# The last pair of batches worked in four parts, one per PSUM bank and batch, in a fused attention kernel

### What is the reference?

```python
def _gat_attention(self_feat, cond_adj, label_bias, Wq, bq, Wk, bk, Wout, bout):
    kv = self_feat[:, :20]                                   # ng = 20 keys
    qh = (self_feat @ Wq.T + bq).reshape(B, N, H, dh)
    kh = (kv @ Wk.T + bk).reshape(B, ng, H, dh)
    aff = jnp.einsum('bnhd,bmhd->bnhm', qh, kh) * (1.0 / np.sqrt(dh))
    aff = jnp.where(cond_adj[:, :, None, :] > 0, aff, NEG) + label_bias[:, :, None, :]
    w = jax.nn.softmax(aff, axis=-1)
    out_t = jnp.einsum('bnhm,bmf->bnhf', w, kv)
    return (jnp.einsum('bnhf,hgf->bnhg', out_t, Wout) + bout.reshape(H, F // H)).reshape(B, N, F)

self_feat = concat(v, q_exp) @ W_self.T + b_self             # q_exp: cond, 0 where a row of v sums to 0
output = self_feat + _gat_attention(d=0) + _gat_attention(d=1)   # two directions, own weights and adjacency
return v + relu(output)
```

### Which lines change?

Batches 30 and 31, the last two, are worked as four parts: part k is batch 2 + k % 2 of the last group and bank k // 2, that is half of the head pairs. The last eight query units are put in the order of the banks, the scores of bank 0 of both batches are issued after query unit 12 (counted from 0 to 15), those of bank 1 after the last one. Every step from the turn to the result and its store is made once for each part, with half of the columns. The results of batches 26 to 29 go from VectorE to ScalarE (clamp) and Pool. x and the output lie in DRAM with the four feature blocks in the order of the banks (0, 2, 1, 3), so a part's half of them is in one piece; x for the last two batches is loaded into the buffer that had held raw x.

```diff
@@ -159,7 +160,9 @@
         MAIN += [("query", G - 1, o) for o in range(2, 4)]
         MAIN += [("heads", G - 2, 1)] + [("query", G - 1, o) for o in range(4, 10)] + [("heads", G - 2, 2)]
         MAIN += [("query", G - 1, o) for o in range(10, 12)] + [("heads", G - 2, 3)]
-        MAIN += [("query", G - 1, o) for o in range(12, 16)] + [("heads", G - 1, b) for b in range(GB)]
+        MAIN += [("query", G - 1, o) for o in range(12, 16)] + [("heads", G - 1, 0), ("heads", G - 1, 1)]
+        MAIN += [("part", G - 1, k) for k in range(4)]
+        BY_BANK = [hp for f in range(2) for hp in range(HP) if hp // 2 % 2 == f]
 
...
+            if half == 1:
+                hp = BY_BANK[hp]
             return hp, slice(half * TOK // 2, (half + 1) * TOK // 2)
...
+            if kind == "part":
+                return sf_added, PARTS + o + 1
...
+        s_last = adj_b[:].bitcast(F32).rearrange("p (a m) -> p a m", m=32)
+
+        x_last = [x_raw[:, k].rearrange("p c t -> p (c t)")[:, 0:FC * N].rearrange("p (c n) -> p c n", c=FC) for k in range(2)]
+
+        def part_of(k):
+            return 2 + k % 2, k // 2
+
+        def part_s(k):
+            b, f = part_of(k)
+            whole = s[(G * GB - 2) % 3][:] if b == 2 else s_last
+            return whole[:, f * HP // 2 * NB:(f + 1) * HP // 2 * NB]
+
+        def part_red(k):
+            b, f = part_of(k)
+            whole = t_red[(G * GB - 2) % 3] if b == 2 else count
+            return whole[:, f * HP // 2 * NB:(f + 1) * HP // 2 * NB]
+
+        def part_w(k):
+            b, f = part_of(k)
+            return w[b % 2][:, f * HP // 2 * NB:(f + 1) * HP // 2 * NB]
...
+
+            def store_part(k):
+                b, f = part_of(k)
+                sp.wait_ge(result_last, k + 1)
+                sp.dma_start(out[(G - 1) * GB + b, :, 2 * f:2 * f + 2], x_last[b % 2][:, 2 * f:2 * f + 2]
+                             ).then_inc(stored[b % 2], 16)
...
+                if n == G:
+                    sp.wait_ge(x_split, 2 * G)
+                    sp.wait_ge(x_paired, 2 * G)
+                    for k in range(2):
+                        sp.dma_start(x_last[k], xT[PARTS + k]).then_inc(last_full[k], 16)
                 store(g, 0)
-                load_res(g, 2)
+                if n < G:
+                    load_res(g, 2)
...
-                store(g, 2)
-            store(G - 1, 3)
+                if n < G:
+                    store(g, 2)
+            for k in range(4):
+                store_part(k)
...
+                mm.then_inc(pv_done, 1)
+
+            def scores_part(f):
+                g = G - 1
+                pe.wait_ge(q_kept, (g + 1) * HP + (f + 1) * HP // 2)
+                pe.wait_ge(s_done, PARTS)
+                for r in range(4):
+                    hp = r // 2 * 4 + f * 2 + r % 2
+                    for k in range(2):
+                        i = PARTS + k
+                        for j in range(4):
+                            to = (j ^ flip(hp, k)) * MP
+                            mm = nc.tensor.matmul(
+                                aff[k][to:to + M, f, r * N:(r + 1) * N], kT[j * MP:(j + 1) * MP, hp, i * M:(i + 1) * M],
+                                qT[j * MP:(j + 1) * MP, hp, (2 + k) * N:(3 + k) * N], start=True, stop=True)
+                mm.then_inc(aff_done, 2)
+
+            def attend_part(k):
+                b, f = part_of(k)
+                g = G - 1
+                own = fresh(("part", g, k))
+                pe.wait_ge(wt_done, PARTS + k + 1)
+                for hp in BY_BANK[f * HP // 2:(f + 1) * HP // 2]:
+                    for e in range(2):
+                        rows, to = slice((e ^ f) * 2 * MP, ((e ^ f) + 1) * 2 * MP), (hp % 2 * 2 + e) * DH
+                        mm = nc.tensor.matmul(own[to:to + DH, hp // 4 * N:(hp // 4 + 1) * N], v_bd[g % 2][rows, b, hp, :],
+                                              wT[b % 2][rows, head_slot(hp), :], start=True, stop=True)
...
             queries(n, HP + 2)
             queries(n, HP + 3)
             attend(g, 3)
-            for o in range(HP + 4, 2 * HP):
+            queries(n, HP + 4)
+            scores_part(0)
+            for o in range(HP + 5, 2 * HP):
                 queries(n, o)
-            scores(n, 2)
             attend(n, 0)
+            scores_part(1)
             attend(n, 1)
-            attend(n, 2)
-            attend(n, 3)
+            for k in range(4):
+                attend_part(k)
 
...
+
+            def exponent_part(k):
+                act.wait_ge(s_shifted, PARTS + k + 1)
+                nc.scalar.activation(part_s(k)[:, :, 0:M], part_s(k)[:, :, 0:M], ACT.Exp).then_inc(s_exped, 1)
...
             query_out(n, 4)
             exponent(g, 3)
             clamp(g, 1)
-            for o in range(5, HP + 4):
+            for o in range(5, HP + 3):
                 query_out(n, o)
+            clamp(g, 2)
+            query_out(n, HP + 3)
             exponent(n, 0)
+            query_out(n, HP + 4)
             exponent(n, 1)
-            for o in range(HP + 4, 2 * HP):
+            clamp(g, 3)
+            for o in range(HP + 5, 2 * HP):
                 query_out(n, o)
-            exponent(n, 2)
-            exponent(n, 3)
+            exponent_part(0)
+            exponent_part(1)
+            clamp(n, 0)
+            clamp(n, 1)
+            exponent_part(2)
+            exponent_part(3)
 
...
+            def turn_part(k):
+                b, f = part_of(k)
+                dve.wait_ge(aff_done, PARTS + 2 * (f + 1))
+                if b == 2:
+                    dve.wait_ge(w_done, PARTS - 2)
+                else:
+                    dve.wait_ge(adj_step, G * 2 * 5)
+                nc.vector.transpose(part_s(k).rearrange("p a m -> p (a m)"), aff[b % 2][:, f]).then_inc(s_done, 1)
+
+            def top_part(k):
+                dve.wait_ge(s_added, PARTS + k + 1)
+                nc.vector.tensor_reduce(part_red(k), part_s(k)[:, :, 0:M], AX_X, ALU.max).then_inc(s_maxed, 1)
+
+            def total_part(k):
+                dve.wait_ge(s_exped, PARTS + k + 1)
+                nc.vector.tensor_reduce(part_red(k), part_s(k)[:, :, 0:M], AX_X, ALU.add).then_inc(s_summed, 1)
+
+            def invert_part(k):
+                dve.wait_ge(s_summed, PARTS + k + 1)
+                nc.vector.reciprocal(part_red(k), part_red(k)).then_inc(s_inverted, 1)
+
+            def turn_weights_part(k):
+                b, f = part_of(k)
+                dve.wait_ge(w_done, PARTS + k + 1)
+                dve.wait_ge(pv_done, (G - 1) * GB + b - 1)
+                nc.vector.transpose(wT[b % 2][:, f * HP // 2:(f + 1) * HP // 2].rearrange("p h n -> p (h n)"),
+                                    part_w(k).rearrange("p a m -> p (a m)")).then_inc(wt_done, 1)
+
+            def add_heads_part(k):
+                b, f = part_of(k)
+                dve.wait_ge(pv_done, PARTS + k + 1)
+                own = sf[(G - 1) % 2][:, :, b, :].rearrange("p (c q) n -> p q c n", q=2)[:, f]
+                nc.vector.tensor_tensor(own, main_bank(("part", G - 1, k))[:, 0:2 * N].rearrange("p (c n) -> p c n", c=2), own,
+                                        ALU.add).then_inc(sf_added, 1)
+
+            def result_part(k):
+                b, f = part_of(k)
+                dve.wait_ge(sf_added, PARTS + k + 1)
+                dve.wait_ge(last_full[b % 2], 16)
+                slot = x_last[b % 2][:, 2 * f:2 * f + 2]
+                own = sf[(G - 1) % 2][:, :, b, :].rearrange("p (c q) n -> p q c n", q=2)[:, f]
+                nc.vector.scalar_tensor_tensor(out=slot, in0=own, scalar=0.0, in1=slot, op0=ALU.max, op1=ALU.add
+                                               ).then_inc(result_last, 1)
...
             turn_scores(n, 1)
             add_heads(g, 2)
             top(n, 0)
-            result(g, 2)
             top(n, 1)
             add_heads(g, 3)
             total(n, 0)
-            result(g, 3)
             invert(n, 0)
             total(n, 1)
             invert(n, 1)
+            turn_part(0)
+            turn_part(1)
             turn_weights(n, 0)
             turn_weights(n, 1)
-            turn_scores(n, 2)
-            turn_scores(n, 3)
+            top_part(0)
+            top_part(1)
             add_heads(n, 0)
-            top(n, 2)
-            result(n, 0)
-            top(n, 3)
+            turn_part(2)
+            turn_part(3)
+            total_part(0)
+            invert_part(0)
+            total_part(1)
+            invert_part(1)
             add_heads(n, 1)
-            result(n, 1)
-            total(n, 2)
-            invert(n, 2)
-            total(n, 3)
-            invert(n, 3)
-            turn_weights(n, 2)
-            turn_weights(n, 3)
-            add_heads(n, 2)
-            result(n, 2)
-            add_heads(n, 3)
-            result(n, 3)
+            top_part(2)
+            top_part(3)
+            turn_weights_part(0)
+            turn_weights_part(1)
+            total_part(2)
+            invert_part(2)
```

(89 more changed lines are left out.)

### What did one profiled run look like?

How to read it: one execution, slowest core, us unless ns; L and a number is a source line. 1 busy time by engine, 2 the same in 40 slices (tenths; PEclk the granted TensorE clock), 3 DMA queues, 4 the chain that set the end, 5 groups by cost and what they waited for, 6 DMA issues and landing times.

```text
span 423.9 us, 11237 instructions
## 1 busy us (share of the span) xinstructions
PE 403.8 (95%) x4820; PEld 337.9 (80%) x4820; DVE 290.9 (69%) x394; ACT 186.3 (44%) x298; POOL 260.4 (61%) x205
## 2 busy tenths in 40 slices
PE   8999999999999999999999999999999999989922
PEld 7799988887888779777877787788778777879921
DVE  2675337219047886888588768958895888686986
ACT  4448293353345434542553364346334542543410
POOL 5361038302446975795779569947995793665752
PEclk9999999999999999999999999999999999999985
DMA  7870295530430345134614460453155211402213
GB/s 240 297 236 2 86 320 157 175 122 0 122 97 2 92 119 164 46 91 122 182 25 134 109 176 25 119 156 121 29 147 172 71 51 50 149 4 100 92 43 118
DMA packets 36112, 48.36 MB, mean 114 GB/s; under 512 B 8792, under 2 KB 21080, under 8 KB 36064
## 3 DMA queue, kind: packets, MB, share of 16 engines
q1 hardware_dynamic: 36064, 47.66, 37.1%
HBM read 35.32 MB, written 11.01 MB: 109 GB/s over the span
## 4 chain that ended last, share of the span: by engine, by line
PE 92%; POOL 3%; DVE 1%; issue 1%; DMA 1%; ACT 0%; SPq 0%; POOLq 0%
PE psum L361 27%; PE psum L362 25%; PE psum L363 25%; PE psum L490 7%; PE psum L509 5%; PE psum L459 1%; PE psum L448 1%; POOL kv_lo L1042 1%; DMA xk_raw<-in_xkT_dram 1%; PE psum L411 1%; POOL s L1051 1%; POOL s L1059 1%; POOL xk_lo L1075 1%; POOL w L1068 0%; DVE s L838 0%
## 5 line engine op out<-in xcount | busy, mean ns | idle before, releaser
L361 PE MATMUL psum<-sf_hi,wq_hi 128*128 128x512 f32 (+1 forms) x288 | 108.8, 378 | 1.1 <-DVE sf_lo L827 1.1
L362 PE MATMUL psum<-sf_lo,wq_hi 128*128 128x512 f32 (+1 forms) x288 | 105.5, 366 | 0.0
L363 PE MATMUL psum<-sf_hi,wq_lo 128*128 128x512 f32 (+1 forms) x288 | 105.3, 365 | 0.0
L653 ACT ACTIVATE qT<-psum,bq_c 128x512 f32<-128x512 f32 (+1 forms) x72 | 45.8, 639 | 87.8 <-PE psum L363 87.4
L1008 POOL TENSOR_TENSOR x_lo<-x_raw,x_hi 128x864 fp32r<-128x864 f32 x16 | 38.9, 2432 | 46.2 <-ACT x_hi L610 46.2
L361 PEld LDWEIGHTS psum<-sf_hi,wq_hi 128*128 128x128 f32 x288 | 54.2, 188 | 16.1 <-issue 5.0
L363 PEld LDWEIGHTS psum<-sf_hi,wq_lo 128*128 128x128 f32 x288 | 54.3, 189 | 9.1
L838 DVE STREAM_TRANSPOSE s<-psum 128x1024 f32<-128x1024 f32 x32 | 39.1, 1227 | 31.9 <-PE psum L490 31.9
L362 PEld LDWEIGHTS psum<-sf_lo,wq_hi 128*128 128x128 f32 x288 | 54.3, 189 | 7.8
L1068 POOL TENSOR_TENSOR w<-s,t_red 128x640 f32<-128x640 f32 x32 | 40.7, 1275 | 26.9 <-DVE t_red L854 26.9
L1051 POOL TENSOR_TENSOR s<-s,comb 128x640 f32<-128x640 f32 x32 | 49.7, 1555 | 8.9 <-DVE s L838 8.6
(11 more groups left out here) (90 smaller groups left out, 755.2 us busy)
## 6 DMA issues: line engine op xcount, KB each, us to landing
x_res<-in_xT_dram SPq DMA_DIRECT2D x32, 256.0 KB, 2.6
out_dram<-x_res SPq DMA_DIRECT2D x32, 256.0 KB, 3.0
x_raw<-in_xrT_dram SPq DMA_DIRECT2D x16, 432.0 KB, 4.1
adj_a<-in_adj_dram SPq DMA_DIRECT2D x8, 440.0 KB, 4.2
adj_b<-in_adj_dram SPq DMA_DIRECT2D x8, 440.0 KB, 4.2
v_dram<-v_out SPq DMA_DIRECT2D x20, 128.0 KB, 2.6
v_bd<-v_dram SPq DMA_DIRECT2D x32, 80.0 KB
stage<-in_WkT_dram SPq DMA_DIRECT2D x8, 256.0 KB, 5.4
```

The lines of the kernel that those rows point to most:

```text
L361: nc.tensor.matmul(ps, a_hi(c), b_hi(c), start=(c == 0), stop=False)
L362: nc.tensor.matmul(ps, a_hi(c), b_lo(c), start=False, stop=False)
L363: mm = nc.tensor.matmul(ps, a_lo(c), b_hi(c), start=False, stop=(close and c == FC - 1))
L653: nc.scalar.activation(qT[:, hp, toks], main_bank(("query", g, o))[:, 0:toks.stop - toks.start], ACT.Identity, bias=bq_c[:, hp:hp + 1]).th ...
```

### What were the times without the change?

| | |
|---|---|
| time, median of 3 runs | 425.86 us (425.66 to 428.42) |
| profiled execution, its own time | 425.75 us |
| profiled execution, span | 423.9 us |
| TensorE matmul busy | 403.8 us (95%) |
| VectorE busy | 290.9 us (69%) |
| Pool busy | 260.4 us (61%) |
| ScalarE busy | 186.3 us (44%) |
| granted TensorE clock, 396 to 403.1 us | 1.00 |
| granted TensorE clock, 403.1 to 412 us | 0.84 |
| granted TensorE clock, 412 to 424 us | 0.50 |

### What was predicted before the run?

After TensorE's last queries, the last two batches' chain of waits was taken as the tail. A 4.3 us gain less 0.4 us gave 425.9 - 3.9 = 422.0 us, 8 times in 10 between 420.2 and 424.6 us.

### Did it help?

The kernel now needs 0.86% less time.

The changed kernel takes 422.0 us (median of 6 runs, 421.2 to 424.2) where the kernel before takes 425.93 us (6 runs beside it, 425.61 to 428.61): a ratio of 0.9914, 95% interval 0.9892 to 0.9937. The profiled execution took 422.14 us with a span of 420.4 us, 3.5 us shorter than before.

The account below looks back on a forecast made before the run.

Parts of the forecast that it names:

- The early half of the scores: In the final stretch, about half of the 2.38 us turn, 3.02 us addition and 2.49 us normalising leaves, filling gaps.
- Moving results from VectorE to Pool: Two earlier batches' results leave VectorE, one having taken 1.24 us there; four more results on Pool cost 1.29 us each.
- smaller instructions and their fixed costs: In the last two batches, the split into smaller instructions was set against the gain, without a size of its own.
- VectorE nearly always busy, last result near 417 us: In the tail, last scores still end near 405 us; last result ends near 417 instead of 421.3 us, worth 4.3 us.
- mutual slowing and fixed queues: In the tail, 0.4 us taken off the gain for VectorE and Pool slowing each other and waits in fixed queues.
- the halved last store: At the end of the kernel, the final store is halved, counted as nothing.
- The strongest way to the other side: VectorE's small steps wait for Pool, overlap is lost, Pool's four results add: about 431 us; slower by over 1%: 0.04.

### Why was the prediction right?

The prediction was 422.0 us and the kernel takes 422.0 us, from 425.93 us. The main cause is the one it named: half of the last pair's scores come out before the last three query units, so Pool and VectorE work through a stretch in which they had waited. With that half scored late again the kernel took 424.19 us. The early start pays in full only because four results left VectorE: with them put back it took 424.31 us. The mechanism was right; that the two numbers agree to 0.1 us is luck, since two of its terms were wrong, by 0.7 and 1.1 us, in opposite directions.

- **The early half of the scores.** Right. Pool had waited 4.45 us before its additions and 1.74 us before its normalising; after the change it has no wait there and is busy 8.77 of 8.90 us from 403.1 to 412 us. With the early scores undone (bank 0 scored after the last query, the orders of VectorE and Pool fitted to that, the parts and the moved results kept) the kernel took 424.19 us instead of 422.0 us, and the stretch from the last query to the last result, with the time of the early scores counted in, grew by 2.3 us.
- **Moving results from VectorE to Pool.** The prediction counted four results on Pool as a cost of 1.29 us each. On Pool each took 1.28 us, as said, but moving them was no net cost. Moved alone, in the kernel before, they brought 0.99 us of the tail and a time of 424.55 us: VectorE lost two results of 1.24 and 1.48 us from its tail, and on Pool one of them filled most of a gap before the normalising. Put back on VectorE, as two halves each, in the changed kernel they cost 2.9 us of the tail and the time was 424.31 us. The reason is in the rows of that run: two halves of a result took 0.75 us on VectorE with Pool idle for most of it, and 1.69 and 1.64 us beside a busy Pool.
- **The steps that add up.** Measured from the last query to the last result, in the order results moved, four parts, early scores, the tail falls by 0.99, 1.27 and 2.32 us, together 4.58 us. The prediction set smaller instructions and their fixed costs against the gain and gave the parts no gain of their own. They do cost: Pool's two halves of a normalising take 2 x 0.73 = 1.46 us where the whole took 1.25 us, and with the parts alone added to the moved results the way from the last query to the turn of the weights that waits for Pool's last pair of normalisings grows from 11.73 to 12.40 us. But from that turn to the last result it falls from 6.13 to 4.19 us, with the weights of bank 0 already turned and applied by then.
- **VectorE nearly always busy, last result near 417 us.** The walk through the new orders gave 417 us; it was 416.76 us in the profiled execution, and 417.71 us in a second one, which reached the last query 0.95 us later. VectorE was busy 8.57 of 8.90 us, or 8.01 us when the stretch is counted from the last query. Pool was fuller still, with 8.77 us either way, and the chain of waits runs through Pool's list from 406 to 412 us.
- **Two terms were mis-sized and partly cancelled.** The estimate expected the last result 4.3 us earlier and took 0.4 us off for mutual slowing and fixed queues; the last result came 4.58 us earlier, 0.7 us more than the 3.9 us that were left. And it counted the halved last store as nothing; the time from the last result to the end of the span rose from 2.6 to 3.6 us. 4.58 - 1.1 = 3.5 us is the difference of the two spans; the medians differ by 3.9 us.
- **Where the 1.1 us at the end went.** It lies in the last stores: before, the last one landed 2.0 us after its issue began, in the changed kernel 3.1 us. It is not, or not mainly, that there are four smaller ones: with two stores of 256 KB instead the time was 421.64 us and the end still 3.2 us. What the profiled executions with parts have in common is a load of 16 KB of instructions among the last stores; the kernel before and the one with only the results moved have none there, and end in 2.5 to 2.6 us. Shifting that load by 64 empty TensorE instructions left it among the stores and changed nothing that can be told (421.55 against 421.90 us). The cause of this part stays open.
- **The strongest way to the other side** was that many small steps wait for Pool in turn and lose all overlap, about 431 us. It did not come: after 403.1 us Pool waited nowhere as long as 0.2 us, and VectorE marked one wait, of 0.64 us.

The Trainium skill, in "SBUF — State Buffer", section "Who interferes with whom", says that a VectorE instruction with both inputs in SBUF contends with a GpSimd (Pool) instruction that reads SBUF, and that a tensor_reduce never does. The traces agree: the result, with both inputs in SBUF, goes from 0.75 to 1.69 us beside Pool, while the half-width reductions take 0.43 to 0.47 us beside it and as long with Pool idle (0.43 to 0.47 us, in the run with the results put back).

### What carries over to other kernels?

At the end of a pipeline, where engines take turns and none is full, look for the part of the last unit that can start before the rest of its input is there; here half of the heads needed only half of the last queries. Such a start pays in full only if the engine that receives the work has room, so look in the same stretch for work that a busy neighbour slows, and move that first. And measure from the last result to the end of the span too: here 1.1 of 4.58 us, about a quarter of the gain, were given back there, where the prediction had counted nothing.

### What did the runs show of the hardware that was not expected?

The last stores end differently. Bytes moved in 40 equal slices, first the kernel before from 418 to 423.9 us (0.15 us a slice), then the changed kernel from 414 to 420.4 us (0.16 us a slice):

```profile
GB/s 0 0 0 0 0 0 0 0 0 0 0 0 0 0 250 347 389 417 320 56 0 0 0 0 0 0 0 0 125 403 403 375 361 111 0 0 0 0 0 0
```

```profile
GB/s 0 0 0 0 0 0 0 0 256 422 358 358 275 326 346 352 326 212 237 352 199 26 109 352 301 64 32 19 26 26 19 26 26 26 0 0 0 0 0 0
q8 instruction: 1, 0.02, 0.9%
```

The last store alone, before and after, with its size and its time from issue to landing in us:

```profile
out_dram<-x_res SPq DMA_DIRECT2D x1, 256.0 KB, 2.0
```

```profile
out_dram<-x_raw SPq DMA_DIRECT2D x1, 128.0 KB, 3.1
```

Before, the last store stops at once. After, some 1.3 us are left at 19 to 32 GB/s, about a sixteenth of the 350 to 420 GB/s that all 16 DMA engines reach, as if one engine still had its share to do. In the five other executions with parts a stretch at 0 to 61 GB/s lies between the bytes of the last stores, and one of the last two issues is long. In the run with the results on VectorE the third of the four last stores took 1.81 us to issue, in the run with late scores the third took 1.70 us, in the padded one the third 1.39 us, in the changed kernel run again the last 1.12 us, and in the run with two stores the last 1.02 us; 0.34 us is usual. The first of these:

```profile
419.85 1.81 SPq L303 DMA_DIRECT2D out_dram<-x_raw  x1
```

An instruction load of 16 KB lies beside each of these. That the load is the cause was argued from this neighbourhood and not shown. The Trainium skill, in "Runtime: NRT & Kernel Launch", section "Instruction fetch mechanics", says that an engine's list is fetched in blocks of 16 KiB over DMA and that the cost is mostly hidden. The size agrees (0.62 MB in 38 loads on the page after); whether it stays hidden beside the last stores of a kernel, no run here decides.
